# Two softplus scratches, a feed-forward quantised from centred values, and a new order of all engines in a decoder layer on one core

## The chip, the cores and the metric

One core of a Trainium2 chip runs the whole layer in one launch. The metric is device time in microseconds, the median of three runs of the same program. The engines are TensorE (PE in the profile; its weight loads are PEld), VectorE (DVE), ScalarE (ACT), GpSimd (POOL) and SyncE (SP, which issues the DMAs).

## The reference

Four sequences of 512 tokens with 512 channels, all fp32. Three blocks follow each other, each with a residual: causal attention behind a layernorm, a selective scan whose gate is the layernorm of the stream, and a feed-forward with quantised activations and ternary weights. Cut to what the change touches:

```python
# x (4, 512, 512), ctx (4, 512, 256), DI = 512, DS = 16
x = x + attention(layernorm(x))            # 16 heads of 32, rotary, causal
# selective scan of ctx, gated by z = layernorm(x)
u     = silu(conv4(in_proj(ctx)) + conv_b)             # (4, 512 channels, 512)
dt, B, C = split(x_proj(u))                            # 16 + 16 + 16 rows
delta = softplus(dt_proj(dt) + dt_b)
for t: state = state * exp(delta_t * A) + (delta_t * u_t) * B_t ; y_t = state . C_t
x = x + (y + D * u) * silu(z)
# feed-forward, 512 -> 2048 -> 512, twice the same step
def bitlinear(x, w):
    xn = (x - mean) / sqrt(var + 1e-6)
    gamma = max(abs(xn))
    x_hat = clip(xn * 128 / gamma, -128 + 1e-6, 128 - 1e-6) * gamma / 128
    return x_hat @ ternary(w)
x = x + bitlinear(gelu(bitlinear(layernorm(x), w_fc)), w_proj)
```

## The kernel before

**Items and their order.** All work is cut into items (`("scan", 17)`, `("fc", 3, 2)`), and each engine runs its list of items in order, with semaphores between engines. The lists are made when the program is built. `schedule()` gives every item a due time from tables (`FRONT`, `SSM_FRONT`, `STATE`, `ATTN`, `TILE`, `PACE`); `follows()` says which engines work on it, how long, and what it waits for; `plan()` then places items one by one, by due time plus a `WEIGHT` for each engine and kind. It also gives each item of TensorE its PSUM bank, and the number of filler transposes (`FILLS`, in `stand_by`, L1582) that TensorE runs while it waits. So any new number in a table can move items on every engine.

**Softplus.** For a batch and a tile of 128 channels (`et`, four of them), the item `dt` is one product on TensorE (L1629) and four passes on ScalarE (Relu, Abs, Exp, Ln at L1455 to L1461) into the scratch `tmp`, 128 x 3 x 512. The item `delta` adds the three parts up in four steps, for batch 0 on VectorE (L1857 to L1863), for the others on POOL (L1259 to L1265). There is one `tmp`, so each `dt` waits for the `delta` before it (`delta_made`). `du` (delta times u) is POOL's.

**Scan.** 160 pieces: 16 states of three batches, in two pieces of 128 x 1024 each, and of the last batch 64 half pieces. For a piece ScalarE makes the decay (exp, L1377), POOL the input (L1248), VectorE runs the scan (L1795, the last batch L1803), TensorE transposes the state (`ht`, L1708), and VectorE adds it, weighted by C, to `y_acc` (L1817). The front of batch 0 before it: in-projection (L1604), convolution (VectorE, L1849), silu (ScalarE, L1430), x_proj (L1613), and the store and broadcast load of B by SP. The constants of x_proj and dt_proj (`load_consts("scan")`) are loaded behind the second chunk of the attention's weights.

**Attention.** 32 slots, eight to a batch, two heads each: scores (L1663), row maximum (VectorE L1888, L1892), exp (L1487), transposes (L1682), product with v. Ahead of a slot stand the rotations of q and k (`rot`, TensorE L1639, VectorE L1872 to L1880), whose result ScalarE and POOL split in a high and a low part (`hi` L1467, `lo` L1285) and SP stores and loads as stacks. Slots and scan pieces share all engines from the front on.

**Feed-forward.** 16 tiles of 128 tokens, from about 770 us on, beside the last batch's half scans, and the last ones behind them. Of a tile:
- `xa`: statistics of x on VectorE, then six small steps on POOL for the gain of both layernorms (the last signals `fx_pow`); `xc`: on VectorE x is centred and scaled by the gain and its absolute maximum taken, then POOL makes the output's scale; `xt`: transposes, split into `xq_hi` (ScalarE) and `xq_lo` (VectorE, L2007).
- `fc`: four quarters of the first product (L1766), each with a gelu on ScalarE (L1546) and statistics on VectorE (L2012).
- `hstat`: mean and variance on VectorE (L2017, `fh_var`), three steps on POOL (L1334 to L1338, `fh_nmr`). `hn`: ScalarE normalises half a tile (L1565), VectorE takes its absolute maximum (L2022). `hscale` (L2028, L2030, POOL L1344), `hq`: scaled to 128 and clipped (L2035).
- `ht_ffn`: 16 transposes (L1757), split into `hq_hi` (ScalarE L1536) and `hq_lo` (VectorE L2007). `proj`: 32 products (L1775) and `y_out` on VectorE (L2042).

## Time and profile before

| | |
|---|---|
| median of three runs | 1136.28 us (1136.28 to 1139.82) |
| the profiled execution | 1134.52 us, its span 1132.7 us |
| mean granted TensorE clock | 0.953 |
| TensorE busy | 1003.6 us, 89% |
| VectorE busy | 958.9 us, 85% |
| ScalarE busy | 793.3 us, 70% |
| GpSimd busy | 625.1 us, 55% |
| moved by DMA | 115.91 MB, mean 102 GB/s |

Busy time is that of the profiled execution's instructions. A share of the span mixes stages with different limits, so stretches are read apart: the front until the first attention slot (98.9 us), batch 0's slots, the middle until some 730 us, the last batch's half scans with feed-forward tiles, and from about 1028 us the tail without scans.

### The profile page before, as it was taken

The numbers are of one execution on the slowest core, as the hardware profiler recorded it, in microseconds if no ns is written. First come the engines' busy times: TensorE is split into PE (matmuls) and PEld (weight loads), VectorE is DVE, ScalarE is ACT, GpSimd is POOL, SyncE is SP. The second block draws the span as 40 slices with busy tenths as digits, with TensorE's granted clock in tenths as the row PEclk, the third lists the DMA queues.
The fourth block names the chain that finished last, engine by engine and source line by source line (L and its number), as shares of the span: only waits on it lengthen the run. The fifth ranks groups of instructions, "written<-read, shape, count | busy, mean of one in ns | idle before, by whom it ended". The sixth has DMA issues, their size and how long they took to land. (4 is left out here: it accounts for less than half of the span.)

```text
span 1132.7 us, 18945 instructions
## 1 busy us (share of the span) xinstructions
PE 1003.6 (89%) x6034; PEld 760.6 (67%) x6034; DVE 958.9 (85%) x1351; ACT 793.3 (70%) x1529; POOL 625.1 (55%) x509
## 2 busy tenths in 40 slices
PE   7998988999988999789899985887888998989997
PEld 5555666669664668556567664676767776878886
DVE  5758898996998869998986789899999999998654
ACT  4656756765786776888767696827988978984432
POOL 1369485554536796456738831569655655544401
PEclk9999999999988999899999986997899999989999
DMA  5325356364435545323555460420111110000000
GB/s 194 114 76 171 109 151 184 105 198 152 116 103 182 154 131 168 103 81 106 167 190 159 139 194 6 175 105 26 41 47 34 38 33 32 26 16 19 10 19 19
DMA packets 59360, 115.91 MB, mean 102 GB/s; under 512 B 8880, under 2 KB 13232, under 8 KB 58240
## 3 DMA queue, kind: packets, MB, share of 16 engines
...
## 5 line engine op out<-in xcount | busy, mean ns | idle before, releaser
L1248 POOL TENSOR_TENSOR hb<-du,b_bc 128x1024 f32<-128x1024 f32 (+1 forms) x160 | 314.8, 1987 | 160.6 <-PE ps L1708 160.6
L1795 DVE TENSOR_TENSOR_SCAN hb<-ps,hb 128x1024 f32<-128x1024 f32 (+1 forms) x128 | 257.4, 2013 | 33.3 <-ACT ps L1377 20.0
L1377 ACT ACTIVATE ps<-delta,a_neg 128x511 f32<-128x511 f32 (+2 forms) x320 | 180.6, 600 | 79.5 <-DVE hb L1795 73.3
L1817 DVE SCALAR_TENSOR_TENSOR y_acc<-ps,ct,y_acc 128x512 f32<-128x512 f32 x256 | 181.2, 740 | 24.5 <-PE ps L1708 23.8
L1708 PE MATMUL ps<-ident,hb 128*128 128x128 f32 x1088 | 160.1, 288 | 43.8 <-DVE hb L1795 12.7
L1708 PEld LDWEIGHTS ps<-ident,hb 128*128 128x128 f32 x1088 | 127.8, 147 | 72.1 <-issue 14.2
L1487 ACT ACTIVATE p_q<-ps,m_col 128x512 f32<-128x512 f32 (+3 forms) x256 | 131.5, 530 | 20.9 <-DVE m_col L1892 12.2
L1639 PE MATMUL ps<-xn_t,w_ring 128*128 128x512 f32 x256 | 117.9, 604 | 0.8 <-DVE o_t L1908 0.6
L1766 PE MATMUL ps<-t_fc,xq_hi 128*128 128x512 f32 x256 | 106.2, 415 | 3.2 <-DVE hq_lo L2007 3.2
L1682 PE MATMUL ps<-ident,p_q 128*128 128x128 f32 x640 | 91.9, 287 | 14.4 <-ACT p_q L1487 7.2
L1503 ACT ACTIVATE p_t<-ps 128x512 f32<-128x512 f32 x160 | 88.2, 605 | 22.9 <-PE ps L1682 22.6
L1775 PE MATMUL ps<-t_pr,hq_hi 128*128 128x512 f32 x256 | 102.2, 399 | 1.9 <-DVE hq_lo L2007 1.9
L1766 PE MATMUL ps<-t_fc,xq_lo 128*128 128x512 f32 x256 | 101.9, 398 | 0.0
L1775 PE MATMUL ps<-t_pr,hq_lo 128*128 128x512 f32 x256 | 101.1, 395 | 0.0
L1892 DVE TENSOR_REDUCE m_col<-ps 128x1 f32<-128x512 f32 (+2 forms) x192 | 88.5, 501 | 8.1 <-PE ps L1667 7.0
L1682 PEld LDWEIGHTS ps<-ident,p_q 128*128 128x128 f32 x640 | 75.0, 147 | 28.5 <-ACT p_q L1487 9.2
L1663 PE MATMUL ps<-k_st,q_st 128*128 128x512 f32 (+3 forms) x256 | 76.5, 374 | 10.5 <-DVE y_acc L1817 7.8
L1639 PEld LDWEIGHTS ps<-xn_t,w_ring 128*128 128x128 f32 x256 | 46.9, 192 | 52.5 <-issue 50.0
L1582 PE MATMUL ps<-ident 128*128 128x128 f32 x478 | 67.4, 292 | 11.2 <-DMA small<-in_small 5.5
L1582 PEld LDWEIGHTS ps<-ident 128*128 128x128 f32 x478 | 59.1, 152 | 18.0 <-DMA small<-in_small 5.5
L1546 ACT ACTIVATE h_sb<-ps,fx 128x512 f32<-128x512 f32 x64 | 42.7, 686 | 30.1 <-PE ps L1766 28.5
L1565 ACT ACTIVATE h_sb<-h_sb,fh 128x1024 f32<-128x1024 f32 x32 | 38.4, 1236 | 30.9 <-POOL fh L1338 30.9
...
## 6 DMA issues: line engine op xcount, KB each, us to landing
...
q_st<-qk_d SPq DMA_DIRECT2D x128, 128.0 KB, 2.8
...
k_st<-qk_d SPq DMA_DIRECT2D x128, 64.0 KB, 2.3
...
```

Of the source, the lines that this page charges most:

```text
L1248: nc.gpsimd.tensor_tensor(piece_of(e, hi, lo).rearrange("p (a n) -> p a n", a=2), du[b % 2][:, 2 * h:2 * h + 2, lo:hi], b_bc[:, i % BC_RIN ...
L1377: ins = nc.scalar.activation(factors(j, hi, lo)[:, (hi - lo) * m + start:(hi - lo) * (m + 1)], delta[b % 2][:, et, lo + start:hi], ACT.Exp ...
L1487: ins = nc.scalar.activation(p_q[:, h, Q_AT[i]:Q_AT[i] + w], src[:, col:col + w], ACT.Exp, bias=m_col[:, i, h:h + 1], accum_out=z_sum[:, b ...
L1582: nc.tensor.transpose(bank(*item)[:, 0:P], ident[:], ident[:])
L1639: mm = nc.tensor.matmul(bank(kind, *a), w_ring[:, c % 2, d, P * half:P * half + P], xn_t[:, d, :], start=(d == 0), stop=(d == KD - 1))
L1682: mm = nc.tensor.transpose(dst[:, at:at + P], p_q[:, h, Q_AT[i] + P * jt:Q_AT[i] + P * jt + P], ident[:])
L1708: mm = nc.tensor.transpose(bank(kind, *a)[:, P * et:P * et + P], piece_of(2 * r + et // 2, hi, lo)[:, at:at + P], ident[:])
L1766: mm = nc.tensor.matmul(bank(kind, t, n), part[:, t % 2, d, :], t_fc[:, d, 512 * n:512 * n + 512], start=(d == 0 and m == 0), stop=(d == K ...
L1775: mm = nc.tensor.matmul(bank(kind, t), part[:, k, :], t_pr[:, k, :], start=(k == 0 and m == 0), stop=(k == FT - 1 and m == 1))
L1795: v.tensor_tensor_scan(h, d, h, 0.0, ALU.mult, ALU.add).then_inc(scan_done, 1)
L1817: v.scalar_tensor_tensor(out=y, in0=bank(kind, r, tb), scalar=ct[:, b % 2, tb, n:n + 1], in1=y, op0=ALU.mult, op1=ALU.add).then_inc(y_free ...
L1892: ins = v.tensor_reduce(m_col[:, i, h:h + 1], src[:, col:col + P * (i + 1)], AX.X, ALU.max, negate=True)
```

## The change

Four things, all in one program:
1. In batch 0 the odd softplus items (`et` 1 and 3) use the tile `gate` as scratch, which is not yet in use then; `tmp` stays with the even ones. So a `dt` of batch 0 waits for the `delta` two before it. The wait is in `scratch_user`.
2. The feed-forward quantises from centred values. `xc` on VectorE only subtracts the mean, and waits for the variance's signal instead of POOL's gain; `hn` on ScalarE makes mean minus h, and waits for VectorE's statistics instead of POOL. The gain is multiplied into the output's scale on POOL (column 12), with the other sign for h. The number of instructions in these items stays as it was. Four waits are added: the aggregation in `xa` and `hstat` of tile t on POOL's gain of tile t - 4, and POOL's `xc` and `hscale` on its own gains.
3. On SP the scan's constants come right behind the in-projection's; the residual's load of batch 0 comes behind the store of x_dbl.
4. Weights and due times are new in nearly all tables, and with them the order of all engines. The order has 100 table loads on ScalarE, 96 before, and 498 filler transposes on TensorE, 478 before. From scan 24 to scan 112 the two orders differ by small exchanges; they differ most ahead of scan 24 and behind scan 112.

The diff, cut to its core:

```diff
@@ plan's weights and due times (two tables of many) @@
- 'act': {'carry': -3.3,
+ 'act': {'carry': -13.8,
...
-PACE = {'slot': 18.0, 'ffn': 597.2, 'tile': 15, 'tail': 835.1, 'tail_step': 6.4, 'tail_load': -19.6}
+PACE = {'slot': 18.0, 'ffn': 597.2, 'tile': 15.5, 'tail': 822.6, 'tail_step': 13.6, 'tail_load': -18.7}
...
+def scratch_user(b, et):
+    i = ET * b + et
+    return None if i < 2 else divmod(i - 2 if b == 0 else i - 1, ET)
...
@@ follows(): what an item waits for, engine by engine @@
     elif kind == "xproj":
-        yield "pe", 3.5, [act("silu", b, ET - 1), sp("wload", 1)]
+        yield "pe", 3.5, [act("silu", b, ET - 1), sp("cload", 0)]
     elif kind == "resid":
-            [pe("pv", SLOTS // 2 - 1)] if b else []
+            [pe("pv", SLOTS // 2 - 1)] if b else [sp("xproj", 0)]
     elif kind == "xc":
-        yield "dve", 1.9, [pool("xa", t), pe("xt", t - 2) if t >= 2 else dve("wo", B - 1, 1, 1)]
+        yield "dve", 1.9, [dve("xa", t), pe("xt", t - 2) if t >= 2 else dve("wo", B - 1, 1, 1)]
     elif kind == "hn":
-        yield "act", 1.3, [pool("hstat", a[0])]
+        yield "act", 1.3, [dve("hstat", a[0])]
...
@@ two scratches @@
+        def scratch(b, et):
+            return gate if b == 0 and et % 2 else tmp
...
@@ SP: wload and cload @@
-                    if c < 2:
-                        load_consts(("rotary", "scan")[c])
+                    if c == 0:
+                        load_consts("rotary")
...
                     if b == 0:
                         load_consts("inproj")
+                        load_consts("scan")
...
@@ POOL: xa, xc, hstat, hscale @@
-                    nc.gpsimd.tensor_scalar(f[:, 7:8], f[:, 2:3], f[:, 3:4], None, ALU.mult).then_inc(fx_pow, 1)
+                    nc.gpsimd.tensor_scalar(f[:, 7:8], f[:, 2:3], f[:, 3:4], None, ALU.mult).then_inc(fx_gain, 1)
...
-                    nc.gpsimd.tensor_scalar(f[:, 12:13], f[:, 8:9], gam[:, 0:1], None, ALU.mult).then_inc(fx_scale, 1)
+                    pool.wait_ge(fx_gain, t + 1)
+                    nc.gpsimd.tensor_scalar(f[:, 12:13], f[:, 8:9], f[:, 7:8], gam[:, 0:1], ALU.mult, ALU.mult).then_inc(fx_scale, 1)
...
-                    nc.gpsimd.tensor_scalar(f[:, 3:4], f[:, 0:1], f[:, 2:3], -1.0, ALU.mult, ALU.mult).then_inc(fh_nmr, 1)
+                    pool.wait_ge(gam_ready, 2)
+                    nc.gpsimd.tensor_scalar(f[:, 3:4], f[:, 2:3], gam[:, 1:2], -1.0, ALU.mult, ALU.mult).then_inc(fh_gain, 1)
...
-                    pool.wait_ge(gam_ready, 2)
-                    nc.gpsimd.tensor_scalar(f[:, 12:13], f[:, 8:9], gam[:, 1:2], None, ALU.mult).then_inc(fh_scale, 1)
+                    pool.wait_ge(fh_gain, t + 1)
+                    nc.gpsimd.tensor_scalar(f[:, 12:13], f[:, 8:9], f[:, 3:4], None, ALU.mult).then_inc(fh_scale, 1)
...
@@ ScalarE: dt, hn @@
-                    if b or et:
-                        delta_made(act, *divmod(ET * b + et - 1, ET))
-                    nc.scalar.activation(tmp[:, 0, :], bank(kind, *a), ACT.Relu, bias=dt_b[:, et, :])
...
+                    if scratch_user(b, et):
+                        delta_made(act, *scratch_user(b, et))
+                    s = scratch(b, et)
+                    nc.scalar.activation(s[:, 0, :], bank(kind, *a), ACT.Relu, bias=dt_b[:, et, :])
...
-                    act.wait_ge(fh_nmr, t + 1)
+                    act.wait_ge(fh_var, t + 1)
                     half = h_sb[:, t % 2, FF // 2 * h:FF // 2 * (h + 1)]
-                    nc.scalar.activation(half, half, ACT.Identity, bias=fh[:, t % 4, 3:4],
-                                         scale=fh[:, t % 4, 2:3]).then_inc(hn_done, 1)
+                    nc.scalar.activation(half, half, ACT.Identity, bias=fh[:, t % 4, 0:1], scale=-1.0).then_inc(hn_done, 1)
...
@@ VectorE: xa, xc, hstat @@
+                    if t >= 4:
+                        dve.wait_ge(fx_gain, t - 3)
                     v.bn_aggr(f[:, 0:2], st_x[:, t % 2]).then_inc(fx_var, 1)
...
-                    dve.wait_ge(fx_pow, t + 1)
...
-                    own.done(v.tensor_scalar(x, x2(t), f[:, 0:1], f[:, 7:8], ALU.subtract, ALU.mult))
+                    dve.wait_ge(fx_var, t + 1)
+                    own.done(v.tensor_scalar(x, x2(t), f[:, 0:1], None, ALU.subtract))
...
+                    if t >= 4:
+                        dve.wait_ge(fh_gain, t - 3)
                     v.bn_aggr(f[:, 0:2], st_h[:, t % 2]).then_inc(fh_var, 1)
```

Three places of the order, in each case a piece before and then the same place in the change. First ScalarE in the front, around batch 0's softplus items. `du_95` is u of batch 1 at this place, and `delta_97` the delta of batch 0.

```order
L1409 ACTIVATE y_acc<-ps 128x512 x4
L1425 ACTIVATE du_95<-ps,small 128x512
L1455 ACTIVATE tmp<-ps,small 128x512
L1456 ACTIVATE tmp<-ps,small 128x512
L1459 ACTIVATE tmp<-tmp 128x512
L1461 ACTIVATE tmp<-tmp 128x512
L1425 ACTIVATE du_95<-ps,small 128x512
L1430 ACT_TABLE_LOAD
L1430 ACTIVATE du_95<-du_95 128x512
L1358 ACT_TABLE_LOAD
L1377 ACTIVATE ps<-delta_97,a_neg 128x511 x2
L1455 ACTIVATE tmp<-ps,small 128x512
```

```order
L1426 ACTIVATE y_acc<-ps 128x512 x4
L1442 ACTIVATE du_95<-ps,small 128x512 x2
L1473 ACTIVATE tmp<-ps,small 128x512
L1474 ACTIVATE tmp<-ps,small 128x512
L1477 ACTIVATE tmp<-tmp 128x512
L1479 ACTIVATE tmp<-tmp 128x512
L1473 ACTIVATE gate<-ps,small 128x512
L1474 ACTIVATE gate<-ps,small 128x512
L1477 ACTIVATE gate<-gate 128x512
L1479 ACTIVATE gate<-gate 128x512
L1394 ACTIVATE ps<-delta_97,a_neg 128x511 x2
```

Before, one softplus item is followed by batch 1's silu and by the first exp of the scan, and then by the next softplus item. Now two follow each other, into `tmp` and `gate`, and the table loads between them and the first exp are gone at this place.

Second, VectorE around its last half scans.

```order
L1803 SCALAR_TENSOR_TENSOR hb<-ps,small,hb 128x256 x2
L1817 SCALAR_TENSOR_TENSOR y_acc<-ps,ct,y_acc 128x512
L2012 BN_STATS st_h<-h_sb 128x6 x2
L1803 SCALAR_TENSOR_TENSOR hb<-ps,small,hb 128x256 x2
L2012 BN_STATS st_h<-h_sb 128x6
L1817 SCALAR_TENSOR_TENSOR y_acc<-ps,ct,y_acc 128x512 x2
L1803 SCALAR_TENSOR_TENSOR hb<-ps,small,hb 128x256 x2
L2007 SCALAR_TENSOR_TENSOR xq_lo<-ps,xq_hi 128x512
L2012 BN_STATS st_h<-h_sb 128x6
L2017 BN_AGGR fh<-st_h 128x2
```

```order
L1820 SCALAR_TENSOR_TENSOR hb<-ps,small,hb 128x256 x2
L2031 BN_STATS st_h<-h_sb 128x6
L2063 SCALAR_TENSOR_TENSOR y_out<-ps,fh,xf 128x512
L2031 BN_STATS st_h<-h_sb 128x6
L2026 SCALAR_TENSOR_TENSOR hq_lo<-ps,hq_hi 128x512 x4
L1834 SCALAR_TENSOR_TENSOR y_acc<-ps,ct,y_acc 128x512
L1990 BN_STATS st_x<-xr_last 128x6
L1994 BN_AGGR fx<-st_x 128x2
L1834 SCALAR_TENSOR_TENSOR y_acc<-ps,ct,y_acc 128x512 x3
L2031 BN_STATS st_h<-h_sb 128x6
L2026 SCALAR_TENSOR_TENSOR xq_lo<-ps,xq_hi 128x512
```

Of the two pieces the one before ends with the statistics of tile 14's quarters; behind the scan of the change stand four `hq_lo`, one `y_out` and the last tile's statistics. Counted over the whole rest of the program, behind the last scan stood 21 statistics of `fc`, 24 `hq_lo`, 2 `y_acc`, 7 `y_out` and 5 `xq_lo`, and now stand 23, 28, 4, 8 and 4.

Third, VectorE in the tail, between tile 14's `hn` and tile 15's `hstat`.

```order
L2022 TENSOR_REDUCE fh<-h_sb 128x1
L2012 BN_STATS st_h<-h_sb 128x6
L2022 TENSOR_REDUCE fh<-h_sb 128x1
L2028 TENSOR_SCALAR fh<-fh 128x1
L2030 RECIPROCAL fh<-fh 128x1
L2035 TENSOR_SCALAR h_sb<-h_sb,fh 128x1024 x2
L2012 BN_STATS st_h<-h_sb 128x6 x3
L2007 SCALAR_TENSOR_TENSOR hq_lo<-ps,hq_hi 128x512 x4
L2017 BN_AGGR fh<-st_h 128x2
```

```order
L2051 RECIPROCAL fh<-fh 128x1
L2056 TENSOR_SCALAR h_sb<-h_sb,fh 128x1024
L2063 SCALAR_TENSOR_TENSOR y_out<-ps,fh,xr_last 128x512
L2056 TENSOR_SCALAR h_sb<-h_sb,fh 128x1024
L2031 BN_STATS st_h<-h_sb 128x6
L2026 SCALAR_TENSOR_TENSOR hq_lo<-ps,hq_hi 128x512 x4
L2031 BN_STATS st_h<-h_sb 128x6 x3
L2038 BN_AGGR fh<-st_h 128x2
```

Before, all of tile 15's statistics but the first stood behind tile 14's `hq`, and `hq_lo` behind them. Now the `y_out` of a projection stands between tile 14's two `hq`, and its `hq_lo` comes ahead of three of the four statistics. On TensorE the order there was: tile 14's first product, all of tile 15's, tile 14's transposes, 15 fillers, projection 14. It is now: projection 13, the first quarter of tile 15, tile 14's transposes, the three other quarters, projection 14; 4 and 14 fillers stand around tile 15's transposes and projection.

## Rows read from the trace of the kernel before

**Rows 1.** The page, busy time and share of the span of each engine
```profile
PE 1003.6 (89%) x6034; PEld 760.6 (67%) x6034; DVE 958.9 (85%) x1351; ACT 793.3 (70%) x1529; POOL 625.1 (55%) x509
```

**Rows 2.** Busy us (and instructions) of each engine in four stretches, clock and DMA behind
```profile
98.90:231.10 132.20, 118.35 (x868) 85.04 (x869) 116.81 (x155) 93.75 (x230) 83.44 (x49) 0.99 0.47 141
...
223.80:731.00 507.20, 447.71 (x2998) 328.97 (x3000) 432.93 (x561) 374.60 (x812) 292.37 (x163) 0.94 0.45 140
...
790.00:1021.80 231.80, 206.65 (x1046) 171.33 (x1045) 223.32 (x360) 199.23 (x292) 133.12 (x174) 0.94 0.11 34
...
1028.00:1129.40 101.40, 98.07 (x505) 81.25 (x503) 65.79 (x112) 39.20 (x58) 27.46 (x41) 1.00 0.04 16
```

**Rows 3.** Timeline of the front: start, us, engine, line, operation, [idle before <-releaser]
```profile
26.31 0.63 ACT L1430 ACTIVATE du<-du 128x512 f32<-128x512 f32 x1 [2.60 <-DVE du L1849]
...
33.15 3.63 PE L1613 MATMUL ps<-du,xp_w 128*48 128x512 f32 x8
...
41.51 0.69 ACT L1455 ACTIVATE tmp<-ps,small 128x512 f32<-128x512 f32 x1 [1.69 <-PE ps L1629]
...
45.33 2.04 ACT L1409 ACTIVATE y_acc<-ps 128x512 f32<-128x512 f32 x4
...
45.50 2.78 POOL L1285 TENSOR_TENSOR hl<-hl 128x1024 fp32r<-128x1024 f32 x1 [1.17 <-ACT hl L1467]
...
46.10 2.72 DVE L1863 TENSOR_TENSOR delta<-delta,tmp 128x512 f32<-128x512 f32 x1
...
48.92 0.69 ACT L1455 ACTIVATE tmp<-ps,small 128x512 f32<-128x512 f32 x1 [0.89 <-DVE delta L1863]
...
53.45 0.69 DVE L1863 TENSOR_TENSOR delta<-delta,tmp 128x512 f32<-128x512 f32 x1
...
54.06 2.31 DVE L1849 SCALAR_TENSOR_TENSOR du<-ps,small,du 128x511 f32<-128x511 f32 x3
...
58.04 2.29 DVE L1795 TENSOR_TENSOR_SCAN hb<-ps,hb 128x1024 f32<-128x1024 f32 x1 [1.67 <-POOL hb L1248]
...
76.51 2.29 DVE L1795 TENSOR_TENSOR_SCAN hb<-ps,hb 128x1024 f32<-128x1024 f32 x1 [4.98 <-POOL hb L1248]
...
98.90 1.34 DVE L1892 TENSOR_REDUCE m_col<-ps 128x1 f32<-128x512 f32 x3
```

**Rows 4.** Groups of the whole run: table loads of ScalarE before an exp item
```profile
L1358 ACT ACT_TABLE_LOAD x45 | 57.7, 1283 | 0.8
```

**Rows 5.** Groups from 790 to 1021.8 us, VectorE, then ScalarE
```profile
L1817 DVE SCALAR_TENSOR_TENSOR y_acc<-ps,ct,y_acc 128x512 f32<-128x512 f32 x52 | 37.1, 738 | 0.9 <-PE ps L1708 0.8
...
L2012 DVE BATCH_NORM_STATS2 st_h<-h_sb 128x6 f32<-128x512 f32 x41 | 27.0, 677 | 0.0
...
L2007 DVE SCALAR_TENSOR_TENSOR hq_lo<-ps,hq_hi 128x512 fp32r<-128x512 f32 x40 | 24.8, 682 | 1.1 <-ACT hq_hi L1536 1.1
...
L2022 DVE TENSOR_REDUCE fh<-h_sb 128x1 f32<-128x1024 f32 x20 | 23.6, 1212 | 1.5 <-ACT h_sb L1565 1.5
...
L2042 DVE SCALAR_TENSOR_TENSOR y_out<-ps,fh,xf 128x512 f32<-128x512 f32 x9 | 6.6, 736 | 1.7 <-PE ps L1775 1.7
...
L1565 ACT ACTIVATE h_sb<-h_sb,fh 128x1024 f32<-128x1024 f32 x20 | 24.0, 1235 | 11.8 <-POOL fh L1338 11.8
```

**Rows 6.** Timeline where the last scan ends, VectorE, then TensorE
```profile
1020.43 1.38 DVE L1803 TENSOR_TENSOR_SCAN hb<-ps,small,hb 128x256 f32<-128x256 f32 x2
...
1027.58 1.04 PE L1708 MATMUL ps<-ident,hb 128*128 128x128 f32 x8
```

**Rows 7.** The chain that ended last: start us, us, what
```profile
1092.96 3.66 PE ps L1766 x16
...
1110.15 7.72 PE ps L1775 x32
...
1121.73 7.72 PE ps L1775 x32
```

**Rows 8.** Timeline of TensorE: the transposes of tile 14
```profile
1105.31 1.94 PE L1757 MATMUL ps<-ident,h_sb 128*128 128x128 f32 x16 [1.45 <-DVE h_sb L2035]
```

More of the change, by code:

```diff
@@ L114 @@
 WEIGHT = {'pe': {'ln1b': 0,
[L115 removed]
+        'inproj': -5.2,
         'xproj': 13.9,
[L117 removed]
+        'ct': -2.2,
         'dt': -3.2,
[L119 to L122 removed]
+        'rot': 18.5,
+        'v': 5.3,
+        's': 6.5,
+        't': -2.3,
         'pv': 1.3,
[L124 to L125 removed]
+        'rz': -4.5,
+        'wo': 11.9,
         'ht': -1.1,
[L127 removed]
+        'gt': 8.0,
         'wtot': 13.2,
@@ L130 @@
         'fc': 0,
-        'ht_ffn': 0.5,
+        'ht_ffn': -7.0,
         'proj': 14.3},
- 'act': {'carry': -3.3,
-         'exp': 0.1,
-         'skip': 6.3,
-         'ht': -0.0,
-         'ln1b': 5.9,
-         'inproj': 2.7,
-         'silu': 3.6,
-         'xproj': -12.7,
-         'ct': -7.4,
-         'dt': 1.8,
-         'hi': 0,
-         'v': 0.9,
-         'e': -6.4,
-         't': 1.7,
+ 'act': {'carry': -13.8,
+         'exp': -1.5,
+         'skip': 7.4,
+         'ht': -1.1,
+         'ln1b': 10.7,
+         'inproj': 1.8,
+         'silu': 4.8,
+         'xproj': -12.7,
+         'ct': -11.7,
+         'dt': 11.5,
+         'hi': -0.1,
+         'v': 2.1,
+         'e': -5.3,
+         't': 1.5,
          'pv': 0.4,
@@ L161 @@
          'rot': 11.1,
-         's': -0.8,
-         'rz': -0.6,
-         'pv': 5.8,
-         'wo': 0.0,
-         'ln2a': 0,
-         'ln2b': 7.5,
+         's': -0.5,
+         'rz': -9.3,
+         'pv': 6.8,
+         'wo': 7.0,
+         'ln2a': 7.2,
+         'ln2b': 1.9,
          'gt': 0,
-         'wtot': 14.5,
-         'tern': -1.0,
-         'xa': -0.3,
+         'wtot': -9.6,
+         'tern': 0.3,
+         'xa': 4.0,
          'xc': -3.4,
-         'xt': -1.5,
-         'ht_ffn': -22.8,
-         'fc': 8.1,
-         'hstat': 2.0,
-         'hn': 2.4,
-         'hscale': -13.2,
-         'hq': -12.8,
-         'proj': 5.6},
- 'pool': {'delta': 0,
-          'dbu': -9.5,
-          'du': 0.7,
+         'xt': -1.3,
+         'ht_ffn': -22.9,
+         'fc': 7.9,
+         'hstat': 13.0,
+         'hn': -8.7,
+         'hscale': -7.3,
+         'hq': -7.1,
+         'proj': 11.7},
+ 'pool': {'delta': -0.2,
+          'dbu': 1.7,
+          'du': 2.9,
           'lo': 0,
@@ L302 @@
  {'gate': [18.0, 20.5, 23.0, 30.5],
-  'gt': [18.4, 26.3, 29, 31.5],
+  'gt': [31.6, 34.1, 36.8, 39.3],
   'xadd': [36.9, 38.9, 40.9, 45.1],
-  'x2store': [37.5, 39.5, 41.5, 43.5]},
- {'gate': [23, 25.5, 28, 30.5],
-  'gt': [25.2, 27.7, 30.2, 32.7],
+  'x2store': [38.8, 40.8, 42.8, 44.8]},
+ {'gate': [23, 25.8, 28, 30.5],
+  'gt': [27.7, 27.7, 30.2, 32.7],
   'xadd': [36, 38, 40, 42],
@@ L619, in follows @@
         yield "dve", 0.5, [dve("hn", *a, 1)]
-        yield "pool", 0.3, [dve(*item), dve("wtot", 1)]
+        yield "pool", 0.3, [dve(*item), pool("hstat", *a)]
     elif kind == "hq":
@@ L667, in plan @@
     held = [[("dve", ("scan", PIECES - 1))] if n in DA_BANKS else [] for n in range(8)]
-    scratch, line, loaded = [], 0.0, "exp"
+    line, loaded = 0.0, "exp"
     out = {engine: [] for engine in queues}
@@ L686, in earliest @@
             at = max(at, bank()[0])
-        if engine == "pe" and item[0] == "dt" and scratch:
-            if scratch[-1] not in over:
+        if engine == "pe" and item[0] == "dt" and scratch_user(*item[1:]):
+            user = scratch_user(*item[1:])
+            made = delta_by(user[0]), ("delta", *user)
+            if made not in over:
                 return None
-            at = max(at, over[scratch[-1]])
+            at = max(at, over[made])
         return at
@@ L737, in plan @@
             over[engine, item] = at + us + 0.2
-        if engine == "pe" and item[0] == "dt":
-            scratch.append((delta_by(item[1]), ("delta", *item[1:])))
     return out, place, fill
@@ L1855, in _ @@
                     dve.wait_ge(sp_ready, ET * b + et + 1)
-                    d = delta[b % 2][:, et, :]
-                    own.done(v.tensor_scalar(d, tmp[:, 1, :], 1.0, 1.0, ALU.add, ALU.subtract))
+                    d, s = delta[b % 2][:, et, :], scratch(b, et)
+                    own.done(v.tensor_scalar(d, s[:, 1, :], 1.0, 1.0, ALU.add, ALU.subtract))
                     own.settle()
-                    own.done(v.tensor_tensor(d, tmp[:, 1, :], d, ALU.subtract))
+                    own.done(v.tensor_tensor(d, s[:, 1, :], d, ALU.subtract))
                     own.settle()
-                    own.done(v.tensor_tensor(d, d, tmp[:, 2, :], ALU.add))
+                    own.done(v.tensor_tensor(d, d, s[:, 2, :], ALU.add))
                     own.settle()
-                    v.tensor_tensor(d, d, tmp[:, 0, :], ALU.add).then_inc(delta_ready["dve"], 1)
+                    v.tensor_tensor(d, d, s[:, 0, :], ALU.add).then_inc(delta_ready["dve"], 1)
                 elif kind == "rot" and a[2] == 0:
```

142 lines of the change are left out of this document (68 added, 74 removed), and 2 rows, old and new, of the table ATTN_END.

## The prediction

> **What bounds the kernel now.** I read the busy shares first, then the busy time by stretch, then the timeline at three places and the chain that ended last. No engine is full over the whole span: TensorE 89% and VectorE 85% lead [rows 1]. By stretch it differs. In the first batch's eight attention slots (98.9 to 231.1 us) TensorE shows 118.4 us busy and VectorE 116.8 of 132.2 [rows 2]: two engines at 89%, neither at its limit. From 223.8 to 731 both leave 60 to 75 of 507 us open [rows 2]. From 790 to 1021.8, where the last batch's half scans and the feed-forward tiles share the engines, VectorE works 223.3 of 231.8 us [rows 2]: that stretch is VectorE's, with only 8.5 us to win by shorter waits. Behind the last scan TensorE shows 98.1 of 101.4 us [rows 2], so from there TensorE's remaining work is the time, until tiles 14 and 15, where the chain runs through every engine [rows 7].
>
> **Front.** Before, the first softplus item begins at 41.51, and the second at 48.92, let go by VectorE's delta of the first [rows 3]; one scratch makes the four items take turns with the four deltas. The first scan starts at 58.04 and the second at 76.51, each waiting for POOL [rows 3]. In the new order x_proj stands right behind the silu of the last tile, which ends at 26.9 (26.31 + 0.63), instead of at 33.15 [rows 3]. With its 3.63 us it ends at 30.5; 0.6 for x_dbl, 1.2 for two copies (a copy of 512 columns is about 0.6, as y_acc's four in 2.04) and 1.3 for a table load (1283 ns) put the first softplus at 33.7 [rows 3, 4]. Two items of 2.7 us (four passes of at most 0.69) now follow each other, into tmp and then gate, their deltas of 2.5 us (four steps of at most 0.69) beside them; behind four y_acc copies and two taps (3.9 us) comes the second pair, done at 48.5, its last delta at 51, half a rotation behind it, and the first scan at 52.3: 5.7 us earlier [rows 3]. Between scans 0 and 1 stand only two convolutions of 2.31 us, so scan 1 (2.29) ends near 61.5, with 2.3 for POOL's product, where it ended at 78.8 [rows 3].
>
> The rotations of the first heads and their POOL work (lo) are moved behind these scans, and with them SP's stores and the loads of the first slot. Between scan 1 and the first maximum of slot 0 VectorE now has 42 us of single durations (38.6 after a tenth is taken off for neighbours that overlap), and about 8 us of waits, 1.3 us in each of six scans that directly follow another and so wait for their exp. That puts slot 0 at 107.9 us (59.2 + 38.6 + 8, and 2 for the queue on TensorE), against 98.9 [rows 3]: attention starts 9.0 us later, but with 15.8 us more of VectorE's rows already done (10 scans instead of 6, and their sums). The two orders meet again at scan 24 and slot 8, which began at 231.1 [rows 2]. Bounds: if VectorE alone sets the pace, the gain is 15.8 less overlaps, 14.6, less 9.0: -5.6 us. If the slots keep their old pace it is +9.0. I take -1: VectorE's load between falls, but TensorE's doesn't, and it was as full [rows 2].
>
> A rule speaks against this part. The row: one delta addition took 2.72 us at 46.10, while POOL's lo ran from 45.50 to 48.28; the same addition without it took 0.69 [rows 3]. The Trainium skill, SBUF — State Buffer, section on who interferes with whom, says that a VectorE instruction with two SBUF inputs and a GpSimd instruction that reads SBUF exclude each other for the whole instruction; the trace agrees by 2.0 us here. In the new order the second and the fourth delta stand beside POOL's du. If each waits out one du (about 1.3 us), the front is 2.6 us later. It is a rival below and not in the sum.
>
> On SP the scan's two constants (128 KB) now stand ahead of two tokens' tiles and both weight chunks, and the residual's 1 MB behind x_dbl's store. The first gives x_proj its weights before the silu ends; the second takes a load out of the way of the others. I cost both at 0.
>
> **Table loads.** The order has 100 loads of ScalarE's tables, 96 before: 4 x 1.28 = 5.1 us [rows 4]. Two lie in the front and fall into its waits for convolutions; the others lie where ScalarE is busy 74 to 86% [rows 2]. I cost them at nothing; uncovered they are 5.1.
>
> **Middle.** From scan 24 to scan 96 the same items stand between the same scans, with small exchanges. I take 0, with 5 us to either side: a fifteenth of the 74 us that VectorE has open there [rows 2].
>
> **Feed-forward.** Centring first lets the x side start without POOL's six steps, and ScalarE's pass over h without POOL's three. ScalarE waited 11.8 us for POOL there, but VectorE only 1.5 us for ScalarE's result [rows 5], as other items stood between. No pass gets shorter: the h pass keeps its 1.2 us, the x pass loses one of two operations on the same 512 columns. So the gain is at least 1.5 and at most the 8.5 us that VectorE has open; I take 2.8, a third.
>
> The added waits cost nothing by themselves: the statistics of tile t wait for POOL's gain of tile t - 4, four tiles or some 90 us back (ten tiles' normalisations lie in 231.8 us [rows 5]), and POOL's scales wait for gains that POOL itself has made.
>
> The order moves VectorE's work behind the last scan: four hq_lo (682 ns), two statistics (677), two y_acc (738), one y_out (736) go behind, one xq_lo comes ahead: 2.7 + 1.4 + 1.5 + 0.7 - 0.7 = 5.6 us [rows 5]. Where VectorE is full, the last scan, which ended at 1021.8 [rows 6], comes 5.3 us earlier (5.6 less overlaps); nothing if a wait takes its place. The last state's transposes stood 5.8 us later, at 1027.58 [rows 6], behind a projection and a quarter of the first product; now they stand ahead of both. Between 0 and -5.8, since banks must come free: I take -2.
>
> Price: TensorE then still has 7.7 (a projection) + 1.8 (a quarter, half of 3.66) - 0.4 (one transposed xq moved ahead) = 9.1 us more to do in the tail [rows 7]. In return the tail loses two gaps. Before, tile 14's transposes waited 1.45 us [rows 8], and its projection began at 1110.15, 2.9 us after they ended [rows 7, 8], filled in part by 15 fillers of the order. Now three quarters of tile 15's first product (5.5 us) stand between them, and tile 14's transposes stand behind a projection. With six fillers fewer (0.7) that is -5.05: net +4.1. The last gap, before 1121.73 [rows 7], stays.
>
> **Sum.** Front -1, middle 0, feed-forward -2.8 - 5.3 - 2 + 4.1 = -6.0: -7.0 us on the profiled execution's 1134.5, so 1127.5. The median of the runs is 1136.28, 1.8 above it: **1129 us**.
>
> **Rivals.** All on the median; a measurement of this kernel can tell about 0.3% (3.4 us) from no change.
> (A) VectorE sets the pace throughout: -5.6 in front and all of its 8.5 us in the feed-forward, -5.6 - 8.5 - 5.3 - 2 + 4.1 = -17.3: 1119. For it: 96% busy from 790 on; against it: TensorE at 89% in the front [rows 2].
> (B) The last scan is no earlier, as in-order waits eat what was moved: feed-forward +4.1 - 1.5 = +2.6, front -1: 1138. For it: ScalarE's queue holds exp items behind table loads there; against it: the 223.3 us.
> (C) Attention, not the scan, sets the pace of the first batch, through the late start of slot 0: eight slots take their 132.2 us again, +9.0 - 6.0 = +3.0: 1139. For it: TensorE at 118.4 in that stretch with the same work to do [rows 2]; against it: VectorE has 14 us less between. It decides from eight slots of 129 us on, and is past 0.3% if slot 0 starts after 108.3.
> (D) The shared port: 2.6 us later than the forecast, 1132.
>
> **How the numbers follow.** Forecast 0.35, A 0.19, B 0.17, C 0.24, D 0.05. Faster by over 0.3%: forecast, A and D, 0.59. Within: B and the mild end of C, 0.21. Slower: the rest of C, 0.20, which with a slot 0 at 111 us and a middle at its upper bound gives 1142 and more. The range reaches from below A (the middle 4 us better) to that: 1115 to 1142, a little under a tenth left out at each end. The forecast and D alone span 1124 to 1133.
>
> **What would show it.** First scan near 52 and second ended by 62; slot 0 near 108, slot 8 not after 231; scan 96 near 730; the last scan ended near 1010 to 1016; from the last state's transposes to the last projection some 105 us without TensorE gaps before tile 14's transposes and projection. A slot 8 at 238 is C, a last scan that keeps its distance to scan 96 (290.8 us, from 731 to 1021.8, [rows 2, 6]) is B. I am wrong if the middle moved by more than 5 us, or if the tail shows new gaps on TensorE.

## The result, and the profile after

The changed kernel takes 1132.74 us (median of 20 runs), the kernel before 1136.28 in runs beside it: a ratio of 0.9969, with a 95% interval of 0.9958 to 0.9980. So it is 3.5 us faster, where 7.3 were forecast. One of the 20 runs was slow (3379 us) and is left out of the ratio. The profiled execution took 1132.71 us with a span of 1130.8, 1.9 below that of before. The kernel before was 1.8 under its median in its profile and the changed one is at its own, so the profiles show 1.9 of the 3.5 us.

The busy time of the engines hardly moved [rows 1]:

```profile
PE 1003.4 (89%) x6054; PEld 762.8 (67%) x6054; DVE 958.6 (85%) x1351; ACT 794.0 (70%) x1533; POOL 630.2 (56%) x509
```

The same table by stretch, first slot 0 to slot 8 of the attention, then scan 24 to scan 96, scan 96 to the end of the last scan, and the tail (busy us and instructions of PE, PEld, DVE, ACT, POOL, then granted clock, DMA share, GB/s):

```profile
108.97:246.40 137.43, 122.67 (x859) 89.34 (x858) 104.45 (x144) 92.21 (x228) 74.39 (x45) 0.95 0.47 141
...
232.30:740.30 508.00, 453.65 (x2994) 332.76 (x2993) 436.64 (x563) 381.02 (x817) 292.68 (x163) 0.95 0.46 141
...
740.30:1019.10 278.80, 240.55 (x1311) 198.94 (x1310) 270.64 (x424) 222.93 (x346) 181.79 (x213) 0.97 0.13 41
...
1023.00:1127.50 104.50, 103.91 (x519) 85.97 (x517) 71.95 (x121) 40.13 (x60) 30.11 (x50) 1.00 0.04 16
```

The eight slots of batch 0 take 137.4 us, where they took 132.2 [rows 2], although VectorE has 104.5 us to do in them instead of 116.8. The clock granted to TensorE differs in them: 0.95 of full speed, where it was 0.99 [rows 2] (means over its two levels, 1.2 and 2.4 GHz). TensorE shows 4.3 us more busy time there with nine instructions fewer, so a part of the 5.2 us may be the clock's. From slot 0 to scan 96 it is 0.95 in both kernels (for the changed one see experiments 7 and 8):

```profile
98.90:731.00 632.10, 558.77 (x3782) 409.94 (x3786) 542.77 (x710) 465.50 (x1038) 373.17 (x209) 0.95 0.46 140
```

From scan 24 to scan 96 the kernel takes 508.0 instead of 507.2 us. The third stretch, for which this is the row of the kernel before,

```profile
731.00:1021.80 290.80, 253.26 (x1339) 211.48 (x1332) 280.73 (x432) 231.06 (x351) 176.70 (x214) 0.94 0.13 41
```

became 12.0 us shorter: VectorE works 10.1 us less in it, and idles 8.2 us instead of 10.1. The tail has no TensorE idle time left to speak of (103.9 of 104.5 us).

The front in the timeline of the changed kernel, which answers to [rows 3]:

```profile
33.09 0.69 ACT L1473 ACTIVATE tmp<-ps,small 128x512 f32<-128x512 f32 x1
...
38.43 1.43 POOL L1288 TENSOR_TENSOR du<-delta,du 128x512 f32<-128x512 f32 x1 [1.85 <-DVE delta L1880]
...
38.76 1.64 DVE L1876 TENSOR_TENSOR delta<-gate,delta 128x512 f32<-128x512 f32 x1
...
47.83 0.63 ACT L1479 ACTIVATE gate<-gate 128x512 f32<-128x512 f32 x1
...
48.49 1.28 DVE L1874 TENSOR_SCALAR delta<-gate 128x512 f32<-128x512 f32 x1 [0.36 <-ACT gate L1479]
...
53.06 2.28 DVE L1812 TENSOR_TENSOR_SCAN hb<-ps,hb 128x1024 f32<-128x1024 f32 x1
...
59.69 2.28 DVE L1812 TENSOR_TENSOR_SCAN hb<-ps,hb 128x1024 f32<-128x1024 f32 x1
...
108.97 1.34 DVE L1909 TENSOR_REDUCE m_col<-ps 128x1 f32<-128x512 f32 x3
```

Softplus starts at 33.09 and ends at 48.46, scan 0 starts at 53.06 and scan 1 ends at 61.97: all within 1 us of what was worked out. And slot 0 starts at 108.97, 10.1 us later than before; 0.7 of that is a later start of the whole execution (TensorE's first instruction at 6.17 instead of 5.46).

What stands in the slots' way is read from the chain that ended last, between 138 and 242 us (start, us, what; L1656 are rotation products, L1669 those of v):

```profile
138.82 3.43 PE ps L1656 x8
...
143.67 3.44 PE ps L1656 x8
...
147.11 6.91 PE ps L1669 x32
...
168.25 3.64 PE ps L1656 x8
...
204.67 4.12 PE ps L1656 x8
...
211.84 3.63 PE ps L1656 x8
...
231.51 3.44 PE ps L1656 x8
...
238.11 3.63 PE ps L1656 x8
```

From 138.8 to 154.0 the chain is on TensorE nearly without a break: two rotations of 3.4 us and the v products of 6.9, which stand between slots 3 and 4. Over 100 to 250 us the rotations alone are 21% of the chain.

Last, the rows that answer to [rows 6 to 8]: scan 96, the last scan, the last state's transposes, tile 14's transposes and the last projection:

```profile
740.30 2.46 DVE L1812 TENSOR_TENSOR_SCAN hb<-ps,hb 128x512 f32<-128x512 f32 x2 [0.68 <-POOL hb L1263]
...
1017.73 1.37 DVE L1820 TENSOR_TENSOR_SCAN hb<-ps,small,hb 128x256 f32<-128x256 f32 x2
...
1022.42 0.60 PE L1725 MATMUL ps<-ident,hb 128*128 128x128 f32 x4
...
1100.66 1.91 PE L1774 MATMUL ps<-ident,h_sb 128*128 128x128 f32 x16
...
1119.80 0.48 PE L1792 MATMUL ps<-t_pr,hq_hi 128*128 128x512 f32 x1 [0.59 <-DVE hq_lo L2026]
```

The last scan ends at 1019.1 (before 1021.8), the last state's transposes at 1023.0 (1028.6), and tile 14's transposes have no wait any more (1.45 us before). From the last state's transposes to the end of the last projection it is 104.5 us, against 100.8.

Put together, against the profile of before:

| stretch | forecast | measured |
|---|---|---|
| until scan 96 (slot 0 +10.1, from there to scan 96 -0.8) | -1 | +9.3 |
| scan 96 to the last scan | -2.8 - 5.3 = -8.1 | -12.0 |
| to the last state's transposes | -2 | -2.9 |
| to the last projection's end | +4.1 | +3.7 |
| sum | -7.0 | -1.9 |

On the way to scan 96 the delay is not even: scan 24 comes 8.5 us later than before (232.3 instead of 223.8), slot 8 15.3 (246.4 instead of 231.1), and scan 96 9.3.

### The profile page after: what moved, and what is told of

It is laid out like the page before. It is cut to its first block, busy times and chain, and to the rows that moved or that the text cites. A ratio compares the mean times of both kernels' runs of the same rounds, so it can differ in the third digit from the quotient of the medians.

```text
span 1130.8 us, 19021 instructions
## 1 busy us (share of the span) xinstructions
PE 1003.4 (89%) x6054; PEld 762.8 (67%) x6054; DVE 958.6 (85%) x1351; ACT 794.0 (70%) x1533; POOL 630.2 (56%) x509
## 4 chain that ended last, share of the span: by engine, by line
PE 54%; DVE 23%; issue 10%; ACT 8%; POOL 3%; DMA 1%; SPq 0%; DVEq 0%; ACTq 0%; POOLq 0%
PE ps L1656 8%; PE ps L1792 7%; PE ps L1725 7%; DVE hb L1812 6%; PE ps L1783 5%; PE ps L1737 5%; PE ps L1669 5%; PE ps L1699 4%; DVE y_acc L1834 4%; PE ps L1711 3%; DVE hb L1820 2%; PE ps L1680 2%; PE ps L1599 2%; DVE m_col L1909 2%; PE ps L1774 2%
## 5 line engine op out<-in xcount | busy, mean ns | idle before, releaser
L1725 PE MATMUL ps<-ident,hb 128*128 128x128 f32 x1088 | 155.4, 286 | 55.6 <-DVE hb L1812 28.6
L1656 PE MATMUL ps<-xn_t,w_ring 128*128 128x512 f32 x256 | 118.3, 605 | 2.9 <-DVE hl L1890 2.9
L1699 PEld LDWEIGHTS ps<-ident,p_q 128*128 128x128 f32 x640 | 78.7, 152 | 32.5 <-ACT p_q L1505 17.3
L1656 PEld LDWEIGHTS ps<-xn_t,w_ring 128*128 128x128 f32 x256 | 47.4, 194 | 55.2 <-issue 49.6
L1294 POOL TENSOR_TENSOR hl<-hl 128x512 f32<-128x512 f32 x16 | 20.4, 1274 | 97.7 <-DVE hl L1897 97.7
```

Of the source, the lines that this page charges most:

```text
L1656: mm = nc.tensor.matmul(bank(kind, *a), w_ring[:, c % 2, d, P * half:P * half + P], xn_t[:, d, :], start=(d == 0), stop=(d == KD - 1))
L1699: mm = nc.tensor.transpose(dst[:, at:at + P], p_q[:, h, Q_AT[i] + P * jt:Q_AT[i] + P * jt + P], ident[:])
L1725: mm = nc.tensor.transpose(bank(kind, *a)[:, P * et:P * et + P], piece_of(2 * r + et // 2, hi, lo)[:, at:at + P], ident[:])
```

## The experiments

The theory after this reading: **the attention slots set the pace until the feed-forward**, so a late slot 0 is lost time, whatever is done before it (S). The rivals: the 9 us arise along the way, in the clock or in the middle's order (M), or early scans are worth their time (V). For the feed-forward: the moved items win the time (O), or the waits taken away do (W), or each needs the other (OW).

Five kernels below differ from the changed one in the order alone. For that the planner takes each engine's kinds of items from a list, and still chooses banks and fillers itself. Experiments 4 and 10 hold the changed order by the same lists. Where the lists move rotations, the order of some weight chunks' loads is swapped with them. The edit, which is the same in all of them but for the lists:

```diff
+ROWS_OF = {
+    'pe': (
+        'ln1b*2 inproj*5 ln1b*2 inproj w xproj w dt ct ht*4 inproj*2 dt*2 w dt xproj w*3 ct dt ht*4 w ht*4 dt w s*5 ht*4 t*2 dt '
...
-                if n == len(items):
+                if n == len(items) or queue != ROWS_OF[engine][len(out[engine])]:
                     continue
```

**1. The front of before in the changed kernel.** Until scan 24 the lists are those of before. VectorE's begins:

```diff
-        'ln1a*2 ln1b*2 ln1a inproj*4 ln1a ln1b*2 ln1a*2 delta*2 rot inproj delta*2 rot scan inproj*2 scan inproj ht*3 scan ht '
+        'ln1a*2 ln1b*2 inproj*2 ln1a inproj ln1a inproj ln1b*2 inproj ln1a rot ln1a inproj ln1b*2 rot delta inproj delta inproj '
```

> The changed kernel with every engine's order of before up to scan 24, its own order from there. In the changed kernel scan 96 starts at 740.3 us, 9.3 later than before (731.0), and slot 0's first maximum at 108.97, 10.1 later. Theory S (the attention slots set the pace up to the feed-forward, so the late slot 0 is the loss): slot 0 near 99, scan 96 at 730 to 733, span 1120 to 1123, 0.8 to 1.0% under the changed kernel and 1.0 to 1.2% under the kernel before. Rival M (the loss arises along the way, in the granted clock of 0.95 and in the middle's order): scan 96 at 736 or later, span 1126 to 1132.

Measured: 1121.95 us, a ratio of 0.9874 (0.9854 to 0.9894) to the kernel before, 1.0% below the changed kernel, with a span of 1118.0. Slot 0's first maximum and scan 96:

```profile
95.13 1.34 DVE L2009 TENSOR_REDUCE m_col<-ps 128x1 f32<-128x512 f32 x3
...
727.48 2.46 DVE L1912 TENSOR_TENSOR_SCAN hb<-ps,hb 128x512 f32<-128x512 f32 x2 [0.68 <-POOL hb L1363]
```

Slot 0 is at 95.1, 3.8 us earlier than before and than expected: the second softplus item waits for no sum here, and some 1 us is an earlier start of the whole front in this execution. Scan 96 follows at 727.5, and the span lies 2.0 us below the range expected. From slot 0 to scan 96 it is 632.3 us: before 632.1, in the changed kernel 631.3. Theory S holds, M falls. It is also the fastest version here that computes the whole layer.

**2. All code of the change in the order of before.** All lists are those of before; the residual's load of batch 0 alone stands behind the store of x_dbl, as the changed code wants it.

> All code of the change (two scratches, centred quantisation, constants) in the order of before on every engine; only the residual's load stands behind the store of x_dbl. Theory O (the items moved on the engines win the 12.0 us between scan 96 and the last scan): within 2 us of before, span 1131 to 1135, scan 96 to last scan 287 to 290. Rival W (the waits taken away win them by themselves): scan 96 to last scan 278 to 283, span 1122 to 1127. In the front both expect no gain above 1 us, since the second softplus item still stands behind a convolution and a table load in ScalarE's order.

Measured: 1129.75 us, ratio 0.9952 (0.9934 to 0.9970), span 1130.5. Scan 96 to the last scan, by the same view as above:

```profile
733.70:1022.90 289.20, 249.94 (x1343) 207.77 (x1336) 278.47 (x432) 229.55 (x351) 177.64 (x214) 0.96 0.13 41
```

That stretch takes 287.8 us from the start of scan 96 to the start of the last scan (289.4 before, 277.4 in the changed kernel), with VectorE at 278.5 us busy to the last scan's end: the code alone takes 2.3 us off VectorE's work there, the order another 7.8. So O holds ahead of the last scan. A granted clock of 0.96, near the changed kernel's 0.97, does not bring the 12 us either. But behind it the code wins more: from the last state's transposes to the end 98.4 us instead of 100.8, and 0.9 us up to them. In the front the expectation of no gain over 1 us was wrong: slot 0 came 2.8 us earlier. The stretch from slot 0 to scan 96 took 637.6 us here, 5 more than in the other kernels with slot 0 at 95 or later. Most of that goes with TensorE's clock in this execution, which took 2.5 us more than the median: from slot 0 to scan 24 the granted clock is 0.95 (before 0.99), and the same 785 instructions keep TensorE busy for 115.2 us instead of 111.1. Some 1.6 us arise behind scan 24; why stays open.

**3. The feed-forward's order of before in the changed kernel**, from scan 104 on.

> The changed kernel up to scan 104, and from there the order of before; centred quantisation throughout. Theory O: the front's 9 us stay lost and the feed-forward wins nothing, span 1138 to 1143, last scan at 1027 to 1031. Rival W: the feed-forward wins as in the changed kernel, span 1129 to 1134, last scan at 1017 to 1022.

Measured: 1137.09 us, ratio 1.0001 (0.9989 to 1.0014), span 1135.6, last scan's end at 1028.1. It lies below the span that O alone expects (1138 to 1143): scan 96 to the last scan, start to start, is 285.7 us, and the tail is again 98.4 us behind the last transposes. From scan 96 to the end of the last projection it is 391.3 us: 398.4 before, 393.5 in experiment 2, 387.2 in the changed kernel. So the code is worth 4.9 to 7.1 us there and the order 4.1 to 6.3, beside the front's loss of 9: neither O nor W alone.

**4. The quantisation of before in the changed order.**

```diff
-                    dve.wait_ge(fx_var, t + 1)
-                    own.done(v.tensor_scalar(x, x2(t), f[:, 0:1], None, ALU.subtract))
+                    dve.wait_ge(fx_gain, t + 1)
+                    own.done(v.tensor_scalar(x, x2(t), f[:, 0:1], f[:, 7:8], ALU.subtract, ALU.mult))
...
-                    act.wait_ge(fh_var, t + 1)
+                    act.wait_ge(fh_gain, t + 1)
-                    nc.scalar.activation(half, half, ACT.Identity, bias=fh[:, t % 4, 0:1], scale=-1.0).then_inc(hn_done, 1)
+                    nc.scalar.activation(half, half, ACT.Identity, bias=fh[:, t % 4, 3:4], scale=fh[:, t % 4, 2:3]).then_inc(hn_done, 1)
```

> The changed kernel's order with the quantisation of before: the gain of POOL is waited for and applied in xc and in the h pass. In the changed order xc stands right behind xa on VectorE in eight of the tiles ahead of the last scan, and POOL's six steps take 2.7 us, so VectorE would wait there. Theory O alone (order is enough): within 3 us of the changed kernel, span 1129 to 1134. Rival OW (the order pays only with centred values): eight waits of 2 to 2.7 us and some of 1.3 us at the h pass, last scan 12 to 22 us later, span 1142 to 1153.

Measured: 1163.23 us, ratio 1.0238 (1.0214 to 1.0261), span 1160.2, 29.4 above the changed kernel; more than the range that OW gave. VectorE's groups from 790 us to the last scan (busy us, mean ns, then idle before them and what ended it):

```profile
L2101 DVE TENSOR_SCALAR xq<-xf,fx 128x512 f32<-128x512 f32 x9 | 4.8, 537 | 14.9 <-POOL fx L1432 13.3 <-PE ps L1871 1.6
...
L2140 DVE TENSOR_REDUCE fh<-h_sb 128x1 f32<-128x1024 f32 x20 | 23.5, 1218 | 7.3 <-ACT h_sb L1680 7.2
```

The subtraction of x waited 13.3 us for POOL, in five waits where eight were expected, and the maximum over h 7.2 us for ScalarE. The last scan ended 22.2 us later than in the changed kernel. In the order of before VectorE waited 1.5 us for ScalarE [rows 5], and for POOL not at all. Behind the last scan another 7.2 us were lost. The new order pays only with the centred values (OW).

**5. The same in the h pass alone** (the last four lines of the diff above, and POOL's three steps that go with them).

> The changed kernel with the quantisation of before in the h pass alone; x stays centred first. Restoring both cost 29.4 us of span. POOL's three steps take 1.2 us ahead of each h pass, where ScalarE's queue and VectorE's maximum wait, 16 tiles: at most 19 us. If the x side's wait in VectorE's own order (xc right behind xa, 2.7 us of POOL) is the greater part: 4 to 10 us above the changed kernel, span 1135 to 1141. If the h pass is: 15 to 19 us, span 1146 to 1150.

Measured: 1142.33 us, ratio 1.0049 (1.0030 to 1.0069), span 1139.3.

```profile
L2003 DVE TENSOR_SCALAR xq<-xf,fx 128x512 f32<-128x512 f32 x9 | 4.2, 472 | 0.4
...
L2042 DVE TENSOR_REDUCE fh<-h_sb 128x1 f32<-128x1024 f32 x20 | 23.5, 1219 | 8.2 <-ACT h_sb L1582 8.1
```

8.1 us of waiting for the h pass, none for x; the span grows by 8.5 us, within the 4 to 10 expected if the x side is the greater part. So of 29.4 us the x side holds some 21, if the two add up; the x side was not restored by itself.

**6. Rotations first**: another front for the changed kernel until scan 24, made by the planner with the first two groups' rotations due at -210 instead of -150.8 to -122.8, and their high and low parts with them. VectorE's list begins:

```diff
-        'ln1a*2 ln1b*2 ln1a inproj*4 ln1a ln1b*2 ln1a*2 delta*2 rot inproj delta*2 rot scan inproj*2 scan inproj ht*3 scan ht '
+        'ln1a*2 ln1b*2 ln1a inproj*4 ln1a ln1b*2 ln1a*2 rot delta*2 rot ln1b delta*2 scan inproj*2 scan inproj ht*2 scan rot '
```

> The changed kernel with another front up to scan 24: rotations of the first two groups of heads due first, both scratches in use, so softplus items and scans early too. Theory S (the slots' pace counts, 631 to 638 us from slot 0's first maximum to scan 96 in six programs so far): the time follows slot 0, whatever the scans do; with slot 0 at 94 to 99 (before 98.9, changed 109.0) scan 96 comes at 726 to 731 and the span is 1116 to 1122. Rival V (early scans count, VectorE's sum): scans 0 and 1 as early as in the changed kernel and slot 0 as early as before would be worth more than the front of before, span 1110 to 1115.

Measured: 1128.88 us, ratio 0.9933 (0.9911 to 0.9956), span 1127.8. A product of POOL and a softplus sum of VectorE beside it, then slot 0 and scan 96:

```profile
48.19 2.80 POOL L1363 TENSOR_TENSOR hb<-du,b_bc 128x1024 f32<-128x1024 f32 x1
...
48.81 2.73 DVE L1978 TENSOR_TENSOR delta<-delta,tmp 128x512 f32<-128x512 f32 x1
...
105.09 1.35 DVE L2009 TENSOR_REDUCE m_col<-ps 128x1 f32<-128x512 f32 x3 [1.34 <-PE ps L1784]
...
737.38 2.45 DVE L1912 TENSOR_TENSOR_SCAN hb<-ps,hb 128x512 f32<-128x512 f32 x2 [0.67 <-POOL hb L1363]
```

Slot 0 came at 105.1, not at 94 to 99, and scan 96 came 632.3 us behind it: the miss is in slot 0, the stretch is as S has it. Part of the miss is in the second row of that view: two steps of a softplus sum took 2.73 and 2.74 us beside POOL's 2.8, instead of 0.69, and the third sum 8.7 us instead of 2.5.

**7 and 8. Half of the scans, half of the rotations**, to ask which engine sets the slots' pace.

```diff
                     if lo == 0:
+                        if j < LAST:
+                            h, d = h[:, 0:L], d[:, 0:L]
                         v.tensor_tensor_scan(h, d, h, 0.0, ALU.mult, ALU.add).then_inc(scan_done, 1)
```

```diff
-                    for d in (range(KD // 2) if first else range(KD // 2, KD)):
+                    for d in ((0,) if first else (KD - 1,)):
```

> The changed kernel with only the first 512 of 1024 columns of each scan piece of batches 0 to 2 (so the output lacks half of these channels' states): VectorE loses 1.15 us in each of 86 pieces between slot 0 and scan 96, 99 us of the 631.3. If VectorE sets the slots' pace: 631.3 falls by 50 to 99 us. If TensorE or the chain through the engines sets it: by 0 to 25.

> The changed kernel with half of the contraction left out in each rotation product on TensorE (so queries and keys are made from half of the channels): 1.8 us less in each of 58 items between slot 0 and scan 96, 52 us of the bits that fill TensorE there (88% busy before). If TensorE sets the slots' pace: 631.3 falls by 25 to 52 us. If VectorE sets it: by 0 to 12. If both do in turns: 10 to 25 here, and some 30 to 50 with half scans.

From slot 0 to scan 96 in the changed kernel, with half scans and with half rotations:

```profile
108.97:740.30 631.33, 562.22 (x3770) 413.42 (x3769) 531.49 (x696) 469.03 (x1038) 363.98 (x205) 0.95 0.46 141
```

```profile
105.60:717.50 611.90, 556.28 (x3769) 406.78 (x3769) 443.49 (x695) 466.62 (x1038) 365.15 (x206) 0.96 0.47 145
```

```profile
106.40:716.90 610.50, 524.01 (x3665) 391.40 (x3665) 529.90 (x695) 468.49 (x1038) 363.51 (x205) 0.95 0.46 145
```

88.0 us less of VectorE shorten the stretch by 19.4; 38.2 us less of TensorE's busy time by 20.8. Neither engine alone sets the pace: the rotations' result is the one expected if both do in turns, and that of the scans lies below the 30 to 50 us that went with it. A us of rotation products taken off TensorE brings 0.54, a us of scans taken off VectorE 0.22. The full spans were 1109.5 and 1108.9 us, one run each.

**9. Slot 0 earlier still**: the front of the first experiment with the second group's rotation and low part moved ahead, and the items up to scan 24 ordered anew behind.

```diff
-        'scan delta rot delta rot scan ht*3 scan ht scan*2 ht*2 rot ht*2 scan rot s*5 ht*3 scan s ht s*4 rz s*3 scan pv s*2 '
+        'scan delta rot*2 delta scan ht*3 scan ht scan*2 ht*2 s*2 ht*2 s*3 rot s scan s*4 ht*4 rz rot scan s*4 scan s*3 ht*4 '
```

> The kernel of the first experiment (front of before up to scan 24, two scratches), with the second group's last rotation and its low part moved ahead of x_proj, of the last softplus sum and of the second scan's product, and slot 0 ahead of the third group's rotations; the items up to scan 24 are ordered anew behind that. Theory S (slot 0's start alone counts): slot 0 at 88 to 92 instead of 95.1, scan 96 another 631 to 633 later at 720 to 725, span 1110 to 1115. Rival P (the start counts only as long as the slots behind it find their rotations and scans ready; here the third and fourth groups come later, so slots 4 to 8 wait): slot 8 no earlier than 231 to 235, span 1117 to 1121.

Measured: 1124.94 us, ratio 0.9902 (0.9873 to 0.9930), span 1119.2. Slot 0, slot 8 and scan 96:

```profile
91.53 0.69 DVE L2009 TENSOR_REDUCE m_col<-ps 128x1 f32<-128x512 f32 x1
...
234.88 1.34 DVE L2009 TENSOR_REDUCE m_col<-ps 128x1 f32<-128x512 f32 x3
...
728.64 2.46 DVE L1912 TENSOR_TENSOR_SCAN hb<-ps,hb 128x512 f32<-128x512 f32 x2 [0.69 <-POOL hb L1363]
```

Rival P holds: slot 0 is 3.6 us earlier than in the first experiment, slot 8 1.6 us later, and scan 96 1.2 us later (this execution began 0.6 us later than that of the first experiment). S holds for a slot 0 that comes later with all that follows it, and ends where slot 0 alone comes earlier. That the slots behind it wait for their own rotations is P's reading; the single waits were not followed.

**10. One scratch in the changed order.**

```diff
-            return gate if b == 0 and et % 2 else tmp
+            return tmp
...
-                    if scratch_user(b, et):
-                        delta_made(act, *scratch_user(b, et))
+                    if b or et:
+                        delta_made(act, *divmod(ET * b + et - 1, ET))
```

> The changed kernel in its own order with one scratch in batch 0 (each softplus item waits for the sum before it). ScalarE's second and fourth item then wait for a sum of 2.5 us each, so scans 0 and 1 come 4 to 6 us later (53.1 and 59.7 in the changed kernel). Theory S: rotations and slot 0 are behind that in part; slot 0 at 109 to 113, and the span grows by as much as slot 0, 0 to 4 us: 1131 to 1135. Rival V (scans early are worth their time): the span grows by the scans' delay, 1135 to 1137, with slot 0 unchanged.

Measured: 1137.02 us, ratio 1.0003 (0.9986 to 1.0021), span 1135.5.

```profile
113.41 1.34 DVE L2007 TENSOR_REDUCE m_col<-ps 128x1 f32<-128x512 f32 x3
...
744.96 2.46 DVE L1910 TENSOR_TENSOR_SCAN hb<-ps,hb 128x512 f32<-128x512 f32 x2 [0.70 <-POOL hb L1361]
```

Slot 0 is 4.4 us later, scan 96 another 631.6 us on, the span 4.7 us longer. Since the new order puts the rotations behind softplus, the scratch is worth these 4.7 us through slot 0.

## Why the prediction was wrong

**The direction was right, the size not; the step that failed is the front's -1.** The prediction took it between -5.6 (VectorE alone sets the pace) and +9.0 (the slots keep their old pace), and chose nearer the lower end, because "VectorE's load between falls". It did fall, and the slots did not get faster: VectorE has 531.5 us to do from slot 0 to scan 96 instead of 542.8, and the stretch takes 631.3 us, against 632.1. The upper bound was the value (+9.3 by scan 96), and rival C the mechanism; its checkpoints, slot 0 past 108.3 and eight slots of 129 us or more, were met with 108.97 and 137.4. C itself had these slots at 132.2: they took 5.2 us more, at a lower granted clock, and that was made up behind slot 8. Experiments 1, 6 and 10 show the old pace with slot 0 at 95.1, 105.1 and 113.4 and the stretch behind at 632.3, 632.3 and 631.6. What VectorE's load is worth there is in the experiment with half scans: 0.22 us for a us, so an engine at 88% beside another at 89% [rows 2] gives back little.

**The feed-forward's -6.0 was mis-sized as well, the other way: -11.2.** Three of its terms:

- The waits, -2.8: the code alone gives -4.9 (experiment 2) to -7.1 (experiment 3). In experiment 2, 1.6 of it lie ahead of the last scan; 0.9 and 2.4 lie behind it. The 2.4 fall ahead of tile 14's projection: in the kernel before the chain runs there through the h pass of tile 14 with POOL's three steps (1098.45 to 1099.68 us), and in experiment 2 through TensorE. The prediction had counted the wait of the h pass only ahead of the last scan.
- The moved work, -5.3: VectorE's work between scan 96 and the last scan fell by 10.1 us, of which some 5 are the items that were moved, as forecast. The rest is in rows that got shorter. First the changed kernel, then the kernel before (x minus its mean, and the two steps that make the ternary weights):

```profile
L1979 DVE SCALAR_TENSOR_TENSOR t_pr<-raw_pr,thr,low 128x2048 fp32r<-128x2048 f32 x4 | 9.4, 2351 | 0.1
...
L2004 DVE TENSOR_SCALAR xq<-xf,fx 128x512 f32<-128x512 f32 x12 | 5.8, 480 | 0.5
...
L1977 DVE TENSOR_SCALAR low<-raw_pr,nthr 128x2048 bf16<-128x2048 f32 x4 | 5.3, 1319 | 0.0
```

```profile
L1962 DVE SCALAR_TENSOR_TENSOR t_pr<-raw_pr,thr,low 128x2048 fp32r<-128x2048 f32 x4 | 11.2, 2793 | 0.1
...
L1985 DVE TENSOR_SCALAR xq<-xf,fx 128x512 f32<-128x512 f32 x12 | 7.7, 639 | 0.1
...
L1960 DVE TENSOR_SCALAR low<-raw_pr,nthr 128x2048 bf16<-128x2048 f32 x4 | 6.6, 1640 | 0.0
```

  The x pass takes 480 ns instead of 639: 501 with the code alone (experiment 2), 537 with two operations in the new order (experiment 4), so the single operation does the greater part. The ternary steps take 2351 and 1319 ns instead of 2793 and 1640, with the code alone as before: in the new order none of the longer ones starts while a product of POOL runs (last section). The prediction had said that no pass gets shorter.
- The last transposes, -2, came as -2.9, and the tail's +4.1 as +3.7.

**The middle's 0 was +0.8.** The table loads' 0 can't be told apart from it: no run here changed their number alone.

**Rival D was there, smaller.** Two softplus steps stood beside POOL's du: 1.64 us instead of 0.69, and 1.28 instead of 0.43 (front, above). That is 1.8 us where 2.6 were asked. In experiment 6 such a step took 2.73 us beside POOL's 2.80. The Trainium skill, SBUF — State Buffer, section on who interferes with whom, says that a VectorE instruction with two SBUF inputs contends with a GpSimd instruction that reads SBUF, and that the lock on the shared ports is exclusive; the 1.64 and the 2.73 agree. The same section of the Trainium skill has a `tensor_scalar` in a two-port mode take the shared pair too; the 1.28 agrees.

So C's front and nearly A's feed-forward came together: +9.3 - 11.2 = -1.9. That the time still came within 4 us of the forecast is luck: two misses of 10.3 and 5.2 us, in opposite directions. Of the checkpoints the first two scans, slot 0, the middle and the tail came nearly as forecast; slot 8, scan 96 at 740.3 and the last scan's end at 1019.1 did not. The prediction had tied its rivals' parts to one another: A took the best of both, C kept the forecast's feed-forward.

Open is what makes one us of rotation products worth 0.54 in the slots; the chain through rotations, v and the slot's own products was read, not tested link by link. The fronts that were tried move the rotations together with slot 0, so which of them starts the pace is open too.
